# Merging the stages before cross attention into one block, and taking every 13th row maximum with ScalarE and GpSimd

### Which function is being tuned?

```python
x = _layernorm(x + _L0_attn_ref(x, ...))            # gather attention
x = _layernorm(x + _L0_xattn_ref(x, ctx_768, ...))  # 16 heads of 8
# _L0_xattn_ref:
q = x @ wq.T + bq;  k = y @ wk.T + bk;  v = y @ wv.T + bv     # split into heads
score = jnp.einsum('bhqd,bhkd->bhqk', q, k) * scale
attn = jax.nn.softmax(score, axis=-1)
out = jnp.einsum('bhqk,bhkd->bhqd', attn, v)
return out.transpose(0, 2, 1, 3).reshape(B, SQ, E) @ wo.T + bo
```

### What was edited?

The gather attention, the layer norm and the cross attention become one block, in which each engine runs the three one after the other with no barrier between. The gather's tiles are taken out of the memory of later tiles (an arena). The keys are projected and split in two parts: eight chunks of 512 during the gather, five during the first unit's max steps; they are stacked in three parts instead of two. In units 1 to 15 every 13th max step (four of 52) goes another way: ScalarE copies the 1024 columns out of PSUM, GpSimd takes them to an eighth in three rounds of six operations each (512, 256 and 128 columns wide), and VectorE reduces what is left of the four at the end of the unit. In the last unit the scores use six banks instead of three, and the sums are folded by transposes and VectorE instead of a matmul with a folding matrix.

```diff
+BY_POOL = 13
...
+def attend_context(m):
+
+    nc = m.nc
     with ExitStack() as ctx:
+        x = Cross(m, ctx)
+        keys = KeyParts(m, x)
+        ln = LayerNorm(m, ctx, "ln0", m.ps[:, 0:2, :].rearrange("p a (b c) -> p (a b) c", c=P),
+                       res=x.prob[:, 4:6, :].rearrange("p a (b c) -> p (a b) c", c=P), bank=2)
+        gather = front(m, x, keys)
+        attend = attention(m, x, keys, ln, ctx)
...
+            gather[0](sp)
+            attend[0](sp)
...
+            gather[4](pool)
+            attend[4](pool)
...
+        keys.stack_first_pair(sp, 1)
+        sp.wait_ge(x.blanked, 2)
+        for hf in range(2):
+            sp.wait_ge(q_low, hf + 1)
+            x.stack_queries(sp, 0, 0, hf * HALF, (hf + 1) * HALF, q_first[hf])
+        keys.stack_first_pair(sp, 2)
...
+    def by_pool(u, n):
+
+        return u > 0 and n % BY_POOL == 0
...
+    def slot_free(pe, s):
+
+        before = sum(by_act[:s + 1])
+        if by_act[s]:
+            pe.wait_ge(copied, before)
+        else:
+            pe.wait_ge(max_done, s + 1 - before)
...
+    def score_bank(u, e):
+        return LAST[e % 6] if u == NU - 1 else S[e % 3]
...
+            if u == NU - 1 and e >= 6:
+                pe.wait_ge(probs, n - 5)
+            elif u == NU - 1 and e >= 3:
+                pe.wait_ge(max_done, reductions(flip_slot(u)))
+            elif n >= 3:
+                pe.wait_ge(probs, n - 2)
+            nc.tensor.matmul(score_bank(u, e), x.ks[g % 2][64 * h:64 * h + 64, t * P:(t + 1) * P],
+                             x.qs[64 * h:64 * h + 64, g, hf * HALF:(hf + 1) * HALF], start=True, stop=True).then_inc(scores, 1)
...
+            if u == NU - 1 and 4 <= j < 4 + NU - 1:
+                fold(j - 4)
...
+            if n % 4 == 1 and EARLY_KEYS + n // 4 < NC:
+                keys.project(pe, EARLY_KEYS + n // 4)
...
+        def take(u, n):
+
+            s, k = slot(u, n), copies(u, n)
+            act.wait_ge(max_ps, s + 1)
+            if k:
+                act.wait_ge(halved, k)
+            nc.scalar.activation(taken[:], A[s % 2], ACT.Copy).then_inc(copied, 1)
+
+        take(1, 0)
+        for u in range(NU):
+            for e in range(EXPS):
+                n = u * EXPS + e
+                act.wait_ge(scores, n + 1)
+                if n >= PROBS:
+                    b, r = divmod(n - PROBS, EXPS)
+                    act.wait_ge(values, b * STEPS + r // 4 + 1)
+                nc.scalar.activation(x.prob[:, n % PROBS, :], score_bank(u, e), ACT.Exp, scale=scale).then_inc(probs, 1)
+                if u and e == 3:
+                    sums(u - 1)
+                tick = TICKS + AHEAD + u * TICKS + 2 * (e // 4) + e % 4 - 1
+                if e % 4 in (1, 2) and tick // TICKS < NU and by_pool(tick // TICKS, tick % TICKS):
+                    take(tick // TICKS, tick % TICKS)
...
+        def maxima(u):
+            dve.wait_ge(max_done, reductions(slot(u, TICKS - 1)))
+            if u:
+                dve.wait_ge(eighths, 4 * u)
+                first = mx[:, u % 2].rearrange("p (h t) c -> p h (t c)", h=2)[:, :, 0:3 * (NC + 3) + 1:NC + 3]
+                m.dve(dve, nc.vector.tensor_reduce(first, eighth[:], AX.X, ALU.max))
...
+                if not by_pool(u, n):
+                    max_tick(u, n)
...
+    def larger(pool, out, p, q, done, count):
+
+        w = p.shape[-1]
+        d, keep = gap[:, :, 0:w], other[:, :, 0:w]
+        m.pool(pool, nc.gpsimd.tensor_tensor(d, p, q, ALU.subtract))
+        m.pool(pool, nc.gpsimd.tensor_scalar(keep, d, 0.0, None, ALU.is_ge))
+        m.pool(pool, nc.gpsimd.tensor_tensor(keep, keep, p, ALU.mult))
+        m.pool(pool, nc.gpsimd.tensor_scalar(d, d, 0.0, None, ALU.is_lt))
+        m.pool(pool, nc.gpsimd.tensor_tensor(d, d, q, ALU.mult))
+        nc.gpsimd.tensor_tensor(out, keep, d, ALU.add).then_inc(done, 1)
+        pool.wait_ge(done, count)
...
+        for u in range(1, NU):
+            for i in range(4):
+                k = 4 * (u - 1) + i
+                pool.wait_ge(copied, k + 1)
+                larger(pool, left[:], taken[:, :, 0:HALF // 2], taken[:, :, HALF // 2:HALF], halved, k + 1)
+                larger(pool, right[:, :, 0:HALF // 4], left[:, :, 0:HALF // 4], left[:, :, HALF // 4:HALF // 2], quartered, k + 1)
+                if i == 0 and u > 1:
+                    pool.wait_ge(hl_ready, u)
```

More of the change, by code:

```diff
@@ L103, in end_stage, with __init__, vector, scalar @@
         self.stage_sems = []
+class LayerNorm:
+    def __init__(self, m, ctx, name, y, res=None, bank=6, out=None):
+        self.m, self.y, self.bank, self.out = m, y, bank, out
+        self.res = res if res is not None else m.sb(name + "_res", [P, TT, P], ctx=ctx)[:]
+        self.stats = m.sb(name + "_stats", [P, TT, 6], ctx=ctx)
+        self.mv = m.sb(name + "_mv", [P, TT, 2], ctx=ctx)
+        self.std, self.rstd = m.sb(name + "_std", [P, TT], ctx=ctx), m.sb(name + "_rstd", [P, TT], ctx=ctx)
+        self.sum_ready, self.stats_ready, self.var_ready, self.std_ready, self.x_ready, self.stored = (
+            m.sem(f"{name}_{s}") for s in ("sum", "stats", "var", "std", "x", "stored"))
+        self.xt_ps = [m.sem(f"{name}_xt_ps{h}") for h in range(2)]
+        self.xt_ready = [m.sem(f"{name}_xt{h}") for h in range(2)]
+    def vector(self, dve):
+        m, nc, res, stats, mv = self.m, self.m.nc, self.res, self.stats, self.mv
+        for g in range(2):
+            nc.vector.tensor_tensor(res[:, 4 * g:4 * g + 4, :], self.y[:, 4 * g:4 * g + 4, :],
+                                    m.xtok[:, 4 * g:4 * g + 4, :], ALU.add).then_inc(self.sum_ready, 1)
+        for t in range(TT):
+            dve.wait_ge(self.sum_ready, 1 + t // 4)
+            nc.vector.bn_stats(stats[:, t, :], res[:, t, :]).then_inc(self.stats_ready, 1)
+        dve.wait_ge(self.stats_ready, TT)
+        for t in range(TT):
+            nc.vector.bn_aggr(mv[:, t, :], stats[:, t, :]).then_inc(self.var_ready, 1)
+        dve.wait_ge(self.std_ready, 1)
+        m.dve(dve, nc.vector.reciprocal(self.rstd[:], self.std[:]))
+        for t in range(TT):
+            nc.vector.tensor_scalar(m.xtok[:, t, :], res[:, t, :], mv[:, t, 0:1], self.rstd[:, t:t + 1],
+                                    ALU.subtract, ALU.mult).then_inc(self.x_ready, 1)
+        if self.out is None:
+            dve.wait_ge(self.xt_ps[0], 1)
+            nc.vector.tensor_copy(m.xT[:, 0:HALF], m.ps[:, self.bank, :]).then_inc(self.xt_ready[0], 1)
+    def scalar(self, act):
+        m, nc = self.m, self.m.nc
+        act.wait_ge(self.var_ready, TT)
+        nc.scalar.activation(self.std[:], self.mv[:, :, 1], ACT.Sqrt, bias=m.eps[:, 0:1]).then_inc(self.std_ready, 1)
+        if self.out is None:
+            act.wait_ge(self.xt_ps[1], 1)
+            nc.scalar.activation(m.xT[:, HALF:NT], m.ps[:, self.bank + 1, :], ACT.Copy).then_inc(self.xt_ready[1], 1)
+    def tensor(self, pe):
+        m, nc = self.m, self.m.nc
+        if self.out is None:
+            for t in range(TT):
+                pe.wait_ge(self.x_ready, t + 1)
+                ins = nc.tensor.transpose(m.ps[:, self.bank + t // 4, (t % 4) * P:(t % 4 + 1) * P], m.xtok[:, t, :], m.ident[:])
+                if t % 4 == 3:
+                    ins.then_inc(self.xt_ps[t // 4], 1)
+    def sync(self, sp):
+        m = self.m
+        if self.out is not None:
+            sp.wait_ge(self.x_ready, TT)
+            sp.dma_start(self.out.rearrange("(t p) d -> p t d", p=P), m.xtok[:]).then_inc(self.stored, 16)
+            sp.wait_ge(self.stored, 16)
@@ L106, in layernorm @@
 def layernorm(m, name, y, out=None):
-    nc = m.nc
     with ExitStack() as ctx:
[L110 to L117, removed]
+        ln = LayerNorm(m, ctx, name, y, out=out)
@@ L119, in _ @@
+        block = ctx.enter_context(m.nc.Block())
         @block.vector
         def _(dve):
[L121 to L135, removed]
@@ L136, in _ @@
-            if out is None:
-                dve.wait_ge(xt_ps, 1)
-                nc.vector.tensor_copy(m.xT[:, 0:HALF], m.ps[:, 6, :])
+            ln.vector(dve)
         @block.scalar
         def _(act):
[L142 to L146, removed]
+            ln.scalar(act)
@@ L148, in _ @@
         @block.tensor
         def _(pe):
[L150 to L155, removed]
+            ln.tensor(pe)
         @block.sync
         def _(sp):
[L159 to L162, removed]
+            ln.sync(sp)
@@ L171, in split3, with __init__, take @@
     nc.vector.tensor_tensor(p3, rest, p2, ALU.subtract).then_inc(done, 1)
+class Arena:
+    def __init__(self, words):
+        self.words, self.at = words, 0
+    def take(self, shape, dt=F32):
+        size = int(np.prod(shape[1:]))
+        n = size if dt == F32 else -(-size // 2)
+        assert self.at + n <= self.words.shape[-1]
+        t = self.words[0:shape[0], self.at:self.at + n]
+        self.at += n
+        t = t if dt == F32 else t.bitcast(dt)
+        names = "abcd"[:len(shape) - 1]
+        if len(shape) > 2:
```

(234 more changed lines are left out.)

836 lines of the change are left out of this document (500 added, 336 removed).

### What does the profiler show before the change?

The page is one execution under the profiler, slowest core; times in us unless marked ns, Lnnn a source line. Parts: engine busy times, 40 slices in busy tenths (PEclk is TensorE's granted clock), DMA queues, the critical chain, the costliest instruction groups (busy, mean ns, idle before and its releaser), DMA issues. The chain is left out here.

```text
span 2330.3 us, 30064 instructions
## 1 busy us (share of the span) xinstructions
PE 1901.5 (82%) x9868; PEld 610.0 (26%) x9868; DVE 1700.8 (73%) x1998; ACT 1206.5 (52%) x2169; POOL 336.3 (14%) x324
## 2 busy tenths in 40 slices
PE   6499999999999999999978863980258996897397
PEld 2242222222222222222333321440022223222243
DVE  4499999999999999999126994024478877887524
ACT  3218888888888888888745630000311540153142
POOL 5400000000000000000002560000401650264012
PEclk9559999999999999999978885975569997999599
DMA  3320020102010100100001103002000000000011
GB/s 76 42 29 1 1 23 1 23 1 23 1 23 1 14 10 5 19 1 1 1 1 36 34 9 147 0 0 66 0 0 0 0 0 9 1 0 9 0 34 29
DMA packets 25623, 39.19 MB, mean 17 GB/s; under 512 B 7585, under 2 KB 20484, under 8 KB 23717
## 3 DMA queue, kind: packets, MB, share of 16 engines
q1 hardware_dynamic: 25366, 37.64, 8.2%
q10 hardware_dynamic: 144, 0.10, 0.0%
HBM read 24.48 MB, written 0.52 MB: 11 GB/s over the span
## 5 line engine op out<-in xcount | busy, mean ns | idle before, releaser
L786 DVE TENSOR_REDUCE at_mx_sb<-ps 128x2 f32<-128x1024 f32 (+1 forms) x832 | 946.0, 1180 | 56.7 <-PE ps L610 45.3
L773 ACT ACTIVATE ca_prob_sb<-ps 128x512 f32<-128x512 f32 x1632 | 845.7, 603 | 171.4 <-PE ps L654 171.4
L654 PE MATMUL ps<-ca_qs_sb,ca_ks_sb 64*128 64x512 bf16 x1632 | 468.0, 387 | 13.2 <-ACT ca_prob_sb L773 4.5
L667 PE MATMUL ps<-ca_prob_sb,at_vs_sb 128*32 128x512 f32 x3264 | 446.4, 609 | 0.2 <-ACT ca_prob_sb L773 0.2
L610 PE MATMUL ps<-ca_ks_sb,ca_qs_sb 64*128 64x512 bf16 (+1 forms) x1664 | 328.8, 389 | 14.3 <-DMA ca_qs_sb<-ca_ao_sb 7.0
L1829 ACT ACTIVATE v_prob_sb<-v_prob_sb 128x512 f32<-128x512 f32 x204 | 126.4, 631 | 276.2 <-DVE v_prob_sb L1850 275.7
L654 PEld LDWEIGHTS ps<-ca_qs_sb,ca_ks_sb 64*128 64x128 bf16 x1632 | 114.3, 93 | 519.1 <-ACT ca_prob_sb L773 457.8
L1241 POOL TENSOR_TENSOR m_part_sb<-m_part_sb,m_ww_sb 128x512 f32<-128x512 f32 x16 | 39.5, 2468 | 1210.1 <-ACT m_part_sb L1222 1210.1
L1850 DVE TENSOR_TENSOR v_prob_sb<-ps,v_minus_sb 128x512 f32<-128x512 f32 x204 | 133.4, 688 | 28.5 <-PE ps L1799 25.7
L1799 PE MATMUL ps<-v_g_sb,va_qimg_sb 128*128 128x512 bf16 x612 | 153.4, 388 | 1.0 <-DVEq L1857 1.0
L1840 POOL TENSOR_TENSOR v_total_sb<-v_total_sb,v_prob_sb 128x512 f32<-128x512 f32 x102 | 130.0, 1274 | 102.2 <-ACT v_prob_sb L1829 102.2
(11 more groups left out here) (430 smaller groups left out, 1623.0 us busy)
## 6 DMA issues: line engine op xcount, KB each, us to landing
s_dft_sb<-c_dft SPq DMA_DIRECT2D x8, 1024.0 KB
ca_ks_sb<-ca_kp_sb SPq DMA_DIRECT2D x14, 306.0 KB
m_w_sb<-m_w SPq DMA_DIRECT2D x16, 256.0 KB, 2.9
ca_ks_sb<-ca_kp_sb SPq DMA_DIRECT2D x14, 204.0 KB
va_vec_sb<-ctx_T SPq DMA_DIRECT2D x1, 2401.5 KB
ca_ao_sb<-ctx_rows SPq DMA_DIRECT2D x3, 576.0 KB, 12.0
ca_ks_sb<-ca_kp_sb SPq DMA_DIRECT2D x14, 102.0 KB
v_odup_sb<-v_o_sb SPq DMA_DIRECT2D x8, 128.0 KB, 2.4
```

The source lines that it names most:

```text
L654: nc.tensor.matmul(S[n % 3], x.ks[g % 2][64 * h:64 * h + 64, t * P:(t + 1) * P], x.qs[64 * h:64 * h + 64, g, hf * HALF:(hf + 1) * HALF], s ...
L667: ins = nc.tensor.matmul(PV[32 * k:32 * k + 32, :], vs[:, v:v + 32], x.prob[:, (n0 + 2 * (t % 2) + h) % PROBS, :], start=t < 2, stop=t >= ...
L773: nc.scalar.activation(x.prob[:, n % PROBS, :], S[n % 3], ACT.Exp, scale=scale).then_inc(probs, 1)
L786: nc.vector.tensor_reduce(mx[:, u % 2].rearrange("p (h t) c -> p h t c", h=2)[:, :, qt, c:c + 1], A[s % 2][:, :, 0:width], AX.X, ALU.max). ...
```

### How fast was the old version?

| | |
|---|---|
| median time | 2330.68 us (2327.7 to 2330.87) |
| profiled execution | 2332.07 us, span 2330.3 us |
| PE busy | 1901.5 us (82%) |
| DVE busy | 1700.8 us (73%) |
| ACT busy | 1206.5 us (52%) |
| POOL busy | 336.3 us (14%) |
| VectorE maximum, 128x1024 from PSUM (L786) | x832, 1180 ns on average, idle before them 56.7 us |
| ScalarE exponential, 128x512 from PSUM (L773) | x1632, 603 ns on average, idle before them 171.4 us |
| GpSimd difference, 128x512 in SBUF (L504) | x12, 1164 ns on average |
| granted TensorE clock, 50 to 130 us | 0.58 |
| granted TensorE clock, 300 to 900 us | 1.00 |

### Did it help?

The kernel now needs 5.3% more time.

The kernel takes 2455.22 us (2449.64 to 2456.91) against 2330.77 us before in the same series: a ratio of 1.0526, 95% interval 1.0511 to 1.0541. It is slower by 124 us.

A forecast was written before the change was run, and what follows sets the result against it. The prediction took a TensorE-ScalarE loop, not VectorE's maxima, to bound the attention units. Copies plus 34, earlier first maximum minus 15, key projections plus 5, last unit minus 18 gave plus 6 us: 2336 us, range 2312 to 2356.

The forecast's parts named there:

- ScalarE's copies: Units 1 to 15: each 1024-column copy holds up the TensorE-ScalarE loop by about 0.58 us, 2.25 us a unit, plus 34 us.
- the merging: Both ends of the attention stage: gives time back, minus 15 at the first maximum, plus 5 for key projections, minus 18 in the last unit.
- keep up: GpSimd's work on the copied columns: at 1.16 us per 512 columns, about 13 us per copy, fast enough to add nothing.
- the maxima were not what bounded a step: Sixteen attention units: a TensorE-ScalarE loop of 2.39 us sets the step, so taking one VectorE maximum in thirteen shortens none.
- first max step 15 us earlier: Start of attention: the norm begins near 51 us and the first maximum comes near 83 us instead of 98.14, minus 15.
- five key projections beside the first unit's maxima: First pass: five key projections share TensorE with it at the half clock, plus 5 us.
- six score banks in the last unit: Last unit: six banks open the loop, 102 exponentials at 0.49 us instead of 2.73 us a step, minus 18 us.

### Why was the prediction wrong?

It said 2336 us, slightly slower; the kernel takes 2455 us. The direction was right, and partly for the reason given: ScalarE's copies do cost more than the merging wins (35 us against 9 us). But most of the loss comes from an engine that the prediction took to keep up. In what follows a unit is one pair of heads with half of the queries, a copy is one of the four max steps of a unit that go by ScalarE and GpSimd, and the flip is TensorE's transpose of a unit's maxima once VectorE has closed them, that is, put the last of them together.

- **The step that failed: "GpSimd, at 1.16 us per 512 columns, should need about 13 us per copy and keep up."** GpSimd needs 17.1 us for a copy. At 1.16 us and in proportion to the width, the eighteen operations of a copy would be 12.2 us. The two-input operations took 1.27, 0.73 and 0.45 us at 512, 256 and 128 columns, the comparisons 1.49, 0.85 and 0.53 us, and some 0.09 us lie between one operation and the next: four of the one and two of the other at each width make 15.5 us of work, and the gaps 1.5 us. The limit was not far away: the 13 max steps from one copy to the next last 15.5 us. Being 10% over it instead of 16% under it turned a side engine into the one that sets the length of a unit: four copies are 68.2 us, and a unit took 63.1 us before.
- **The main cause of the 124 us is GpSimd's chain.** Each unit's maxima can only be closed when GpSimd has reduced the fourth copy; VectorE waits 5.5 us for that, TensorE stands at the flip for 5.6 us, and the unit takes 71.7 us instead of 63.1 us. With GpSimd's rounds cut from six operations to four (10.7 us a copy) and ScalarE's copies untouched, the kernel took 2357.9 us: 97 us of the loss belong to the chain. With three copies a unit instead of four, GpSimd's operations unchanged, it took 2351.1 us, 104 us less than the change.
- **A wait at the flip stops more than the maxima.** TensorE works in order, and the fourth score matmul and the value matmuls of the present unit stand behind the flip; so ScalarE's exponentials ran dry for 4.5 us there, and the steps after it ran at a lower granted clock (0.75 on average over 11 us). What the clock alone cost was not measured; without the stall, in the kernel with short GpSimd rounds, it stayed at 1.00.
- **Borne out: the maxima were not what bounded a step.** The prediction read that from the last unit, which has no maxima and the same 2.39 us from one group of exponentials to the next. Taking 60 maxima from VectorE shortened no unit in any run; its idle time rose by 140 us in the change and by 122 us in the kernel with short GpSimd rounds. No run took maxima away without adding copies.
- **Right in kind and size: ScalarE's copies cost.** It gave them 34 us, at 0.58 us a copy and 2.25 us a unit. The kernel with short GpSimd rounds differs from the one with no copies by 35 us, and its units by 2.0 us; that is all that the copies bring beside GpSimd's chain. A step with a copy in it took 2.88 us instead of 2.39 us, so one copy costs 0.49 us.
- **Merging, half right.** Its three terms (first max step 15 us earlier, five key projections beside the first unit's maxima 5 us, six score banks in the last unit 18 us) come to 28 us won. The first max step was put at 83 us and began at 84.4 us. From there the maxima of the first unit took 73.7 us instead of 65.6 us, 8 us more and not 5. For the last unit, with no copies at all the time from the last closing of maxima to the norm after attention is 68.8 us instead of 90.3 us, 21.5 us less. What the prediction overlooked is the order of one DMA queue: the rows of the first unit's maxima, which the first scores need, wait 20.6 us behind 42 transfers of queries for later units, which before were issued by 151.4 us, ahead of the maxima at 166.35 us. Sent ahead of them, with everything else as in the change, the kernel took 2433.5 us, 22 us less. So the merging alone (no copies) won only 9.3 us, 2322.6 against 2331.9 us.

The terms, each the difference of two measured kernels: merging -9, ScalarE's copies +35, GpSimd's chain +97, together +123 us. The prediction had -28, +34 and nothing.
